# An attention stage: another issuer for the row maxima, another place for the q/k pieces, another order of transfers

## The chip, the cores and the metric

The kernel runs on one core of one Trainium2 chip. The metric is the device time of one execution in microseconds: 5389.76 us in the median of three runs of the kernel before (5382.87 to 5402.77). A program has five instruction streams: TensorE (PE, with its weight loads PEld), VectorE (DVE), ScalarE (ACT), GpSimd (POOL) and SyncE (SP). Each works in its own order, and they wait for each other by semaphores. DMAs are issued from one of these streams and run on shared DMA engines.

## The reference, cut to what matters

Each of 8 batch elements (1024 tokens, 256 channels) goes through attention with 16 heads of 16 channels, and then through two layers of windowed attention with an MLP. Only the first part is touched here.

```python
mod = (_silu(L0_c) @ L0_wmod).reshape(8, 6, 1, -1)
sa, ca, ga, sb, cb, gb = (mod[:, n] for n in range(6))     # ga, gb: at least 0.25 in size
h = _layernorm(x) * (1 + ca) + sa
q, k, v = heads(Wq, bq), heads(Wk, bk), heads(Wv, bv)
att = softmax(where(causal, q @ k.T / sqrt(d), -inf))
x = x + ga * ((att @ v) @ Wp + bp)                          # x1 in the kernel
h = _layernorm(x) * (1 + cb) + sb                           # f in the kernel
x = x + gb * ffn(h)                                         # two layers, untouched
```

## The kernel before

**Stages.** `modulation_stage` makes the rows `mod`. `attention_stage` goes through the 8 batch elements ("turns") and stores x1 and f of each in DRAM. Then `layer_stage` runs twice. Only `attention_stage` is changed.

**Turns, groups, steps.** The 16 heads are 4 groups of 4 heads. A group has 12 steps (`STEPS1`: the half of the queries, the block of 128 keys). A step makes scores of its key block for two pairs of heads, takes their exponentials on ScalarE and multiplies them with the values (`meet_values`, L924) one step later. The loop body of turn i runs groups 1, 2, 3 of turn i and then group 0 of turn i + 1; there are 7 bodies, after a lead with group 0 of turn 0 and before a closing part with groups 1 to 3 of the last turn.

**Two passes.** The softmax needs each row's maximum first. In a first pass (`first_pass`, L882) TensorE makes the scores, masks them, and VectorE takes row maxima (L1050), two units a step, some steps ahead of the second pass. In step 8 of a group TensorE turns the maxima of the next group (`turn_maxima`, L895), ScalarE rounds them to a high part (`maxima_high`, L742), and in step 9 VectorE makes the low part (`maxima_low`, L1065). Both parts lie in `m_part`. `pass_maxima` (L533) copies them by four small DMAs into extra rows of `q_st`, so that the second pass (`scores`, L907) subtracts the maxima within the product. TensorE waits for these four before the first score of a group: `pe.wait_ge(max_loaded[g].sem, max_loaded[g].at(a, NMAX))`.

**Preparing the next turn.** Between these, TensorE fills PSUM banks for the next turn: it turns x (`xT`, group 1, step 0), and projects q and k (`qk`, eight pieces: four matrices of 128 columns, two halves of the tokens each) and v. `PREP_AT` says in which group and step. ScalarE (`qk_high`, L717) and VectorE (`qk_low`, L1029) split each piece into a high and a low part in `qk_p`, which has one buffer for each parity of the matrix number. So the third matrix's first piece waits until the first matrix's parts are stored (`parts_stored`). SP stores them in DRAM (`store_parts`, L510) and loads them back in stacked form (`load_stacks`, L523: twelve DMAs of 128 KB for a group). All fills share three banks in turn, in one fixed order.

**Finishing a turn.** In group 0, the output is turned and projected (steps 3 to 7), gated and added to x1 by GpSimd; VectorE takes x1's statistics, and GpSimd modulates f (L634, L638, L641). SP stores x1 and f.

**Order on SP.** SP's stream is one hand-written order. In the body of turn a (`later_groups`) it goes: stacks of group 1, parts 2 and 3, maxima of group 3; stacks of 2, maxima of 0; stacks of 3, maxima of 1; store of x1; `begin_next` (load of x and `mod_in`, parts 0 and 1, stacks of 0); maxima of 2; store of f; load of `modb` and of x for x1.

## Time and profile before

| What | Value |
|---|---|
| Median of three runs | 5389.76 us (5382.87 to 5402.77) |
| The profiled execution | 5402.77 us, span 5400.6 us |
| TensorE busy | 4307.3 us, 80% |
| VectorE busy | 3296.9 us, 61% |
| ScalarE busy | 2603.0 us, 48% |
| GpSimd busy | 1863.4 us, 35% |
| Mean granted TensorE clock | 0.893 |
| DMA on the SP queue | 193.19 MB, 14.3% of 16 engines |

The span runs from the first to the last instruction; the profiled execution's own time is 2.2 us more. A wait in a row stands in brackets: how long the engine was idle before the instruction, and what ended it. A granted clock of 1.00 is 2.4 GHz, 0.50 is 1.2 GHz.

### The profile page before, as it was taken

Reading aid. Unit: us, or ns where it says so; the run is one execution under the profiler, and the core shown is the slowest. Engines: PE = TensorE matmul, PEld = TensorE weight load, DVE = VectorE, ACT = ScalarE, POOL = GpSimd, SP = SyncE. Lnnn points to the kernel's source line nnn. Section 1 sums busy time; section 2 is a strip of 40 time slices with the busy share of each in tenths; the row PEclk is TensorE's granted clock in tenths of the full one; section 3 lists DMA queues with packets and bytes.
Section 4 is the critical chain, followed back from the end, with each engine's and each line's share of the span. In section 5 each row is a group of like instructions: output and inputs, shape, how many; then the busy total and the mean of one; then the engine's idle time right before and its main releaser. Section 6 shows DMA issues by size and latency. Waiting matters only on the chain. (4 is left out here: it accounts for less than half of the span.)

```text
span 5400.6 us, 99884 instructions
## 1 busy us (share of the span) xinstructions
PE 4307.3 (80%) x33294; PEld 3127.9 (58%) x33294; DVE 3296.9 (61%) x7541; ACT 2603.0 (48%) x5522; POOL 1863.4 (35%) x1466
## 2 busy tenths in 40 slices
PE   4888889888958887887888878587878778787886
PEld 2444445444426666666666666466666666666665
DVE  5566667666737575565756657375756657565564
ACT  1454545454535454454545545354545445454453
POOL 2032223232314343333433334243434444343443
PEclk6899989998979899988989989798989989898998
DMA  5233342344220000000000000100000000000000
GB/s 130 66 69 81 98 99 67 86 96 96 51 74 11 13 11 14 14 11 14 11 13 13 12 16 11 63 13 22 11 20 17 16 21 16 20 18 16 22 13 19
DMA packets 148565, 200.27 MB, mean 37 GB/s; under 512 B 21708, under 2 KB 122536, under 8 KB 148016
## 3 DMA queue, kind: packets, MB, share of 16 engines
q1 hardware_dynamic: 148016, 193.19, 14.3%
q8 instruction: 315, 5.16, 0.4%
q14 instruction: 234, 1.92, 0.1%
HBM read 116.02 MB, written 67.68 MB: 34 GB/s over the span
## 5 line engine op out<-in xcount | busy, mean ns | idle before, releaser
L1598 POOL TENSOR_TENSOR b_e<-b_e,b_share 128x512 f32<-128x512 f32 (+1 forms) x512 | 529.7, 1035 | 1291.1 <-DVE b_share L2028 1290.9
L1050 DVE TENSOR_REDUCE a_mx<-a_ring 128x2 f32<-128x1024 f32 (+3 forms) x768 | 721.1, 956 | 335.5 <-PE a_ring L882 201.0
L728 ACT ACTIVATE a_e_t<-a_ring 128x1024 f32<-128x1024 f32 (+3 forms) x768 | 617.2, 810 | 625.1 <-PE a_ring L869 464.4
L1699 ACT ACTIVATE b_e<-b_e,b_bias 128x256 f32<-128x256 f32 (+1 forms) x1024 | 498.7, 488 | 615.7 <-DVE b_bias L2008 613.9
L1804 PE MATMUL b_bank_m<-b_h_t_hi,b_w_hi 128*128 128x256 f32 x1584 | 475.8, 300 | 95.3 <-issue 72.5
L1804 PE MATMUL b_bank_p<-b_wqkv_hi,b_turned_hi 128*128 128x512 f32 x768 | 375.8, 489 | 185.1 <-ACT b_qk L1671 140.7
L907 PE MATMUL a_ring<-a_q_st,a_k_st 50*128 50x512 f32 (+3 forms) x1536 | 351.3, 456 | 144.7 <-DMA a_q_st<-a_m_part 70.4
L1804 PE MATMUL b_bank_m<-b_h_t_lo,b_w_hi 128*128 128x256 f32 x1584 | 461.2, 291 | 0.0
L1804 PE MATMUL b_bank_m<-b_h_t_hi,b_w_lo 128*128 128x256 f32 x1584 | 460.6, 291 | 0.0
L2104 DVE SCALAR_TENSOR_TENSOR b_ag<-b_bank_m,b_b_c,b_ag 128x256 f32<-128x256 f32 x396 | 191.4, 483 | 401.0 <-ACT b_ag L1727 395.9
L2008 DVE CUSTOM_DVE_ANT_0 b_e<-b_bank_s,b_mask,b_scale_q 128x256 f32<-128x256 f32 (+1 forms) x1024 | 432.8, 460 | 0.0
L907 PEld LDWEIGHTS a_ring<-a_q_st,a_k_st 50*128 50x128 f32 x1536 | 151.2, 194 | 411.8 <-issue 228.7
L1804 PEld LDWEIGHTS b_bank_m<-b_h_t_hi,b_w_hi 128*128 128x128 f32 x1584 | 318.0, 201 | 111.6 <-issue 104.3
L1727 ACT ACTIVATE b_ag<-b_bank_m,b_b_c 128x256 f32<-128x256 f32 x396 | 188.2, 475 | 401.9 <-PE b_bank_m L1804 399.7
L882 PE MATMUL a_ring<-a_k_st,a_q_st 48*128 48x512 f32 (+3 forms) x1536 | 334.7, 433 | 55.9 <-ACT a_e_t L728 26.0
L1863 PE MATMUL b_bank_et<-b_ident,b_e 128*128 128x128 f32 x1920 | 346.8, 305 | 39.8 <-ACT b_e_t L1783 36.3
L924 PE MATMUL a_outp<-a_e_t,a_v_t 128*32 128x512 f32 (+3 forms) x3072 | 346.4, 525 | 9.7 <-ACT a_e_t L728 6.7
L1876 PE MATMUL b_bank_ot<-b_e_t,b_v 128*64 128x128 f32 x3840 | 352.4, 304 | 0.0
L1851 PE MATMUL b_bank_s<-b_k_hi,b_q_hi 64*128 64x256 f32 (+1 forms) x1024 | 202.9, 386 | 172.3 <-DVE b_bias L2008 115.4
L1804 PE MATMUL b_bank_p<-b_wqkv_hi,b_turned_lo 128*128 128x512 f32 x768 | 335.2, 436 | 0.0
L1804 PE MATMUL b_bank_p<-b_wqkv_lo,b_turned_hi 128*128 128x512 f32 x768 | 334.6, 436 | 0.0
L1615 POOL TENSOR_TENSOR b_hid_lo<-b_ag,b_hid_hi 128x768 fp32r<-128x768 f32 x132 | 237.7, 1822 | 267.6 <-ACT b_hid_hi L1735 267.6
(229 smaller groups left out, 10984.5 us busy)
## 6 DMA issues: line engine op xcount, KB each, us to landing
a_q_st<-a_parts_q SPq DMA_DIRECT2D x192, 128.0 KB, 4.9
a_k_st<-a_parts_k SPq DMA_DIRECT2D x192, 128.0 KB, 7.4
b_fl<-f_rows SPq DMA_DIRECT2D x72, 256.0 KB, 4.0
a_parts_q<-a_qk_p SPq DMA_DIRECT2D x16, 1024.0 KB, 4.0
a_parts_k<-a_qk_p SPq DMA_DIRECT2D x16, 1024.0 KB, 4.0
a_xl<-in_L_attn_x SPq DMA_DIRECT2D x9, 1024.0 KB, 5.3
f_rows<-b_fr SPq DMA_DIRECT2D x33, 256.0 KB, 2.1
b_x_l<-x_rows SPq DMA_DIRECT2D x33, 256.0 KB, 3.0
```

What stands on the lines that cost most here:

```text
L728: act.activation(e_t[:, step % 2, 2 * pair:2 * pair + 2, 0:cols], slot[:, :].rearrange("p (h t) -> p h t", h=2)[:, :, 0:cols], ACT.Exp).th ...
L882: mm = pe.matmul(slot[:, 512 * r:512 * r + cols], q_st[rows, 2 * g + pair, t * P:(t + 1) * P], k_st[rows, 2 * g + pair, 512 * piece:512 * ...
L907: mm = pe.matmul(slot[:, 512 * r:512 * r + cols], k_st[rows, 2 * g + pair, s * P:(s + 1) * P], q_st[rows, 2 * g + pair, lo:lo + cols], sta ...
L924: mm = pe.matmul(outp[32 * h:32 * h + VW, lo:512], v_t[:, s, 4 * g + h, :], e_t[:, (g * NSTEP + n) % 2, h, 0:512 - lo], start=(s == 0), st ...
L1050: dve.reduce_max(mx[:, g % 2, :, pair, piece, t:t + 1], slot[:, :].rearrange("p (r c) -> p r c", r=2)[:, :, 0:cols], AX.X)\
L1598: pool.tensor_tensor(weights, weights, share[:, pp, :].unsqueeze(2) .broadcast_to([P, 2, 2 * WIN - lo]), ALU.mult).then_inc(e_done.sem, 1)
L1615: pool.tensor_tensor(hid_p[1][:, ms, :], ag[:, ms, 0, :], hid_p[0][:, ms, :].bitcast(F32), ALU.subtract).then_inc(hid_lo.sem, 1)
L1699: ins = act.activation(weights, weights, ACT.Exp, scale=-1.0, bias=bias[:, pp, hh:hh + 1], accum_out=total[:, pp, hh:hh + 1])
L1804: mm = pe.matmul(out, lhs(a), rhs(b), start=(first and j == 0), stop=(last and j == 2))
L1863: mm = pe.transpose(slot[:, at:at + WIN], e[:, pp % E_RING, hh, b * WIN:(b + 1) * WIN], ident[:, :])
L1876: mm = pe.matmul(bank["ot"][D2 * hh:D2 * (hh + 1), p * WIN:(p + 1) * WIN], v[:, u % 3, 2 * p + hh, :], e_t[:, pp % 2, 2 * hh + b, :], star ...
L2008: dve.tensor_tensor_reduce(out=e[:, pp % E_RING, hh, lo:], in0=src[:, lo:2 * WIN], in1=mask[:, int(w > 0 and w % K_RING == 0), lo:], scale ...
```

## The change

It has four parts. (1) The eight q/k pieces stand in steps 1 to 8 of group 1; before, four stood in steps 1, 3, 5, 7 of group 1 and four in the same steps of group 2. (2) `pass_maxima` moves from SP to ScalarE: it is issued after the exponentials of step 9. (3) SP's stream becomes one body a turn: load `modb` and x for x1 (each behind the store of the turn before), load x and `mod_in`, store parts 0 and 1, load stacks 0, store parts 2 and 3, then the stacks of groups 1 to 3 as their places come free, store x1, store f. (4) ScalarE's inverse root for f and VectorE's x1 statistics come one step earlier.

```diff
--- before.py
+++ after.py
@@ -277,7 +277,7 @@
 
 PREP_AT = {(1, 0): [("xT", 0), ("xT", 1)]}
 for _n, (_m, _half) in enumerate((m, half) for m in (0, CK, 1, CK + 1) for half in range(2)):
-    PREP_AT[1 + _n // 4, 1 + 2 * (_n % 4)] = [("qk", _m, _half)]
+    PREP_AT[1, 1 + _n] = [("qk", _m, _half)]
 for _q, _at in enumerate(((3, 7), (3, 9), (3, 10), (0, 0))):
     PREP_AT[_at] = [("v", _q)]
 MATRICES = (0, CK, 1, CK + 1)
@@ -526,73 +526,43 @@
                 sp.wait_ge(values_met.sem, values_met.at(i, g * NSTEP))
                 sp.sem_inc(stacks_free.sem, 1)
 
-            def pass_maxima(g, a):
-                sp.wait_ge(max_taken.sem, max_taken.at(a, g + 1))
-                for r in range(2):
-                    for j in range(2):
-                        sp.dma_start(q_st[64 * r + KROWS + j:64 * r + KROWS + j + 1, 2 * g:2 * g + 2, :]
-                                     .rearrange("j p (b t) -> j (p b) t", t=P).bitcast(F32),
-                                     m_part[2 * TB * r:2 * TB * (r + 1), j, :].bitcast(F32))\
-                          .then_inc(max_loaded[g].sem, 16)
-
-            def load_rows(a):
-                sp.wait_ge(f_stored.sem, f_stored.at(a, 0))
-                sp.dma_start(modb[:, :, :].rearrange("p r c -> p (r c)"), mod_rows(a, 2, NMOD - 1))\
-                  .then_inc(mod_loaded.sem, 16)
-                sp.wait_ge(x1_stored.sem, x1_stored.at(a, 0))
-                sp.dma_start(x1[:, :, :], rows_of(x_in, a)).then_inc(xr_loaded.sem, 16)
-
-            def store_x1(a):
-                sp.wait_ge(x1_done.sem, x1_done.at(a, 2))
-                sp.dma_start(rows_of(x1_dram, a), x1[:, :, :]).then_inc(x1_stored.sem, 16)
-
-            def begin_next(a):
-                load_x(a + 2, (a + 2) % turns)
-                store_parts(0, a + 1)
-                store_parts(1, a + 1)
-                load_stacks(0, a + 1)
-
-            def later_groups(a, last=False):
-
-                scores_are_met(2, a)
-                load_stacks(1, a + 1)
-                store_parts(2, a + 1)
-                store_parts(3, a + 1)
-                pass_maxima(3, a)
-                scores_are_met(3, a)
-                load_stacks(2, a + 1)
-                pass_maxima(0, a + 1)
-                scores_are_met(4, a)
-                load_stacks(3, a + 1)
-                pass_maxima(1, a + 1)
-                store_x1(a)
-                if not last:
-                    begin_next(a + 1)
-                pass_maxima(2, a + 1)
-                sp.wait_ge(f_done.sem, f_done.at(a, 1))
-                sp.dma_start(rows_of(f_dram, a), f_t[:, :, :]).then_inc(f_stored.sem, 16)
-                load_rows(a + 1)
-
             store_parts(0, 0)
             store_parts(1, 0)
             load_stacks(0, 0)
             load_x(1, 1)
             store_parts(2, 0)
             store_parts(3, 0)
-            for g in range(1, G1):
-                load_stacks(g, 0)
-            pass_maxima(0, 0)
-            load_rows(0)
-            pass_maxima(1, 0)
-            begin_next(0)
-            pass_maxima(2, 0)
-            with sp.Fori(0, turns - 2) as i:
-                later_groups(i)
-            later_groups(turns - 2, last=True)
-            pass_maxima(3, turns - 1)
-            store_x1(turns - 1)
-            sp.wait_ge(end_done, 2)
-            sp.dma_start(rows_of(f_dram, turns - 1), f_t[:, :, :]).then_inc(f_stored.sem, 16)
+            load_stacks(1, 0)
+            load_stacks(2, 0)
+            load_stacks(LAST, 0)
+
+            def body(i, closing=False):
+                sp.wait_ge(f_stored.sem, f_stored.at(i, 0))
+                sp.dma_start(modb[:, :, :].rearrange("p r c -> p (r c)"), mod_rows(i, 2, NMOD - 1))\
+                  .then_inc(mod_loaded.sem, 16)
+                sp.wait_ge(x1_stored.sem, x1_stored.at(i, 0))
+                sp.dma_start(x1[:, :, :], rows_of(x_in, i)).then_inc(xr_loaded.sem, 16)
+                if not closing:
+                    load_x(i + 2, (i + 2) % turns)
+                    store_parts(0, i + 1)
+                    store_parts(1, i + 1)
+                    load_stacks(0, i + 1)
+                    store_parts(2, i + 1)
+                    store_parts(3, i + 1)
+                    for g in range(1, G1):
+                        scores_are_met(g + 1, i)
+                        load_stacks(g, i + 1)
+                sp.wait_ge(x1_done.sem, x1_done.at(i, 2))
+                sp.dma_start(rows_of(x1_dram, i), x1[:, :, :]).then_inc(x1_stored.sem, 16)
+                if closing:
+                    sp.wait_ge(end_done, 2)
+                else:
+                    sp.wait_ge(f_done.sem, f_done.at(i, 1))
+                sp.dma_start(rows_of(f_dram, i), f_t[:, :, :]).then_inc(f_stored.sem, 16)
+
+            with sp.Fori(0, turns - 1) as i:
+                body(i)
+            body(turns - 1, closing=True)
             sp.wait_ge(f_stored.sem, f_stored.at(turns, 0))
             sp.wait_ge(x1_stored.sem, x1_stored.at(turns, 0))
             sp.wait_ge(x_loaded.sem, x_loaded.at(turns, 1))
@@ -741,6 +711,15 @@
                         act.wait_ge(loaded.sem, loaded.at(a, NMAX if other < g else 0))
                     act.activation(m_part[:, 0, :], misc[0:4 * TB, 0:P], ACT.Copy).then_inc(max_hi.sem, 1)
 
+                def pass_maxima(g, a):
+                    act.wait_ge(max_taken.sem, max_taken.at(a, g + 1))
+                    for r in range(2):
+                        for j in range(2):
+                            act.dma_start(q_st[64 * r + KROWS + j:64 * r + KROWS + j + 1, 2 * g:2 * g + 2, :]
+                                          .rearrange("j p (b t) -> j (p b) t", t=P).bitcast(F32),
+                                          m_part[2 * TB * r:2 * TB * (r + 1), j, :].bitcast(F32))\
+                               .then_inc(max_loaded[g].sem, 16)
+
                 if mode == "lead":
                     inverse_root(act, chain, "x", 0)
                     for c in range(CK):
@@ -750,6 +729,7 @@
                             qk_high(("qk", m, half), 0)
                     inverse_root(act, chain, "x", 1)
                     maxima_high(0, 0)
+                    pass_maxima(0, 0)
                     act.wait_ge(lo_split, 1)
                 for g, a in groups(mode, i):
                     nxt, nxt_a = (g + 1) % G1, a + (g + 1) // G1
@@ -771,10 +751,12 @@
                                     high(what, yT_hi, i)
                             if (g, n) == (2, 9):
                                 inverse_root(act, chain, "x", i + 2)
-                            if (g, n) == (0, 11):
+                            if (g, n) == (0, 10):
                                 inverse_root(act, chain, "f", i)
                         if n == 8 and has_maxima(mode, g):
                             maxima_high(nxt, nxt_a)
+                        if n == 9 and has_maxima(mode, g):
+                            pass_maxima(nxt, nxt_a)
                 if mode == "closing":
                     copy_output(LAST, 1, i)
                     for c in range(CK):
@@ -1170,9 +1152,9 @@
                                 variances("x")
                             if (g, n) == (2, 11):
                                 nearer("x", i + 2)
+                            if (g, n) == (0, 8):
+                                x1_statistics(0, i)
                             if (g, n) == (0, 9):
-                                x1_statistics(0, i)
-                            if (g, n) == (0, 10):
                                 step(x1_statistics(1, i))
                                 variances("f")
                             if (g, n) == (0, 11):
```

SP's stream, before, from the store of the first matrix's parts to the store of f (`a_m_part` are the maxima, `a_max_taken` says that they are ready, `a_qk_split` that pieces are):

```order
L510 DMA a_parts_q<-a_qk_p 128x2x1024 [waits a_qk_split]
L509 REGISTER_ALU
L510 DMA a_parts_k<-a_qk_p 128x2x1024 [waits a_qk_split]
L516 ISA
L523 DMA a_q_st<-a_parts_q 16x2x1024 [waits a_parts_stored1,a_parts_stored0]
L523 DMA a_q_st<-a_parts_q 16x2x1024 x5
L523 DMA a_k_st<-a_parts_k 16x2x1024 x6
L530 REGISTER_ALU
L533 DMA a_q_st<-a_m_part 1x16x128 [waits a_max_taken]
L533 DMA a_q_st<-a_m_part 1x16x128 x3
L573 DMA f_rows<-a_f_t 128x8x256 [waits a_f_done]
```

After, the same two stores of parts stand behind the waits for the stores of f and x1, at the head of the body:

```order
L541 ISA [waits a_f_stored]
L541 DMA a_modb<-mod_rows 128x768
L544 ISA [waits a_x1_stored]
L544 DMA a_x<-in_L_attn_x 128x8x256
L501 ISA
L502 ISA [waits a_prep_full2]
L502 DMA a_xl<-in_L_attn_x 128x8x256
L503 ISA
L503 DMA a_mod_in<-mod_rows 128x512
L509 ISA
L510 DMA a_parts_q<-a_qk_p 128x2x1024 [waits a_qk_split]
```

The DMAs of the maxima are gone from this stream. The store of f is now the last DMA of the body, and the head of the next body waits for it.

ScalarE's stream, before, in steps 9 and 10 of group 1 (`a_e_t` are exponentials; each row's wait names the bank or product that it needs):

```order
L742 ACTIVATE a_m_part<-a_misc 32x128 [waits a_max_loaded3,a_max_loaded2]
L724 REGISTER_ALU
L726 REGISTER_ALU [waits a_s_full0]
L728 ACTIVATE a_e_t<-a_ring 128x2x384 [waits a_values_met]
L724 REGISTER_ALU
L728 ACTIVATE a_e_t<-a_ring 128x2x384 [waits a_s_full2]
L724 REGISTER_ALU
L726 REGISTER_ALU [waits a_s_full1]
L728 ACTIVATE a_e_t<-a_ring 128x2x256 [waits a_values_met]
```

After, the four DMAs stand between the exponentials of step 9 and those of step 10:

```order
L712 ACTIVATE a_m_part<-a_misc 32x128 [waits a_max_loaded3,a_max_loaded2]
L694 REGISTER_ALU
L696 REGISTER_ALU [waits a_s_full1]
L698 ACTIVATE a_e_t<-a_ring 128x2x384 [waits a_values_met]
L694 REGISTER_ALU
L698 ACTIVATE a_e_t<-a_ring 128x2x384 [waits a_s_full0]
L718 DMA a_q_st<-a_m_part 1x16x128 [waits a_max_taken]
L718 DMA a_q_st<-a_m_part 1x16x128 x3
L694 REGISTER_ALU
L696 REGISTER_ALU [waits a_s_full2]
L698 ACTIVATE a_e_t<-a_ring 128x2x256 [waits a_values_met]
```

ScalarE's stream, after, in steps 4 and 5 of group 1, where the second matrix's last and the third matrix's first piece stand:

```order
L681 REGISTER_ALU
L687 ACTIVATE a_qk_p<-a_ring,a_b_qk 128x512 [waits a_prep_full1]
L694 REGISTER_ALU
L698 ACTIVATE a_e_t<-a_ring 128x1024 [waits a_values_met,a_s_full2]
L694 REGISTER_ALU
L698 ACTIVATE a_e_t<-a_ring 128x1024 [waits a_s_full1]
L684 REGISTER_ALU [waits a_prep_full0]
L687 ACTIVATE a_qk_p<-a_ring,a_b_qk 128x512 [waits a_parts_stored0]
L694 REGISTER_ALU
```

The piece in step 5 waits for `a_parts_stored0`, the store of the first matrix's parts. Before, the piece in this step was the second matrix's first one, and the third matrix's came in group 2.

## Rows read from the trace of the kernel before

**Rows 1.** The page's engine table: busy us, share of the span, instructions.
```profile
PE 4307.3 (80%) x33294; PEld 3127.9 (58%) x33294; DVE 3296.9 (61%) x7541; ACT 2603.0 (48%) x5522; POOL 1863.4 (35%) x1466
```

**Rows 2.** Waits of TensorE, 130 to 1570 us: us in total, times, longest.
```profile
PE a_ring L907 <- DMA a_q_st<-a_m_part: 70.4, 11, 10.5
```

**Rows 3.** Timeline of SyncE's DMA issues, 700 to 800 us: start, us, line, tiles.
```profile
738.15 0.37 SPq L510 DMA_DIRECT2D a_parts_q<-a_qk_p  x1
752.76 0.36 SPq L510 DMA_DIRECT2D a_parts_k<-a_qk_p  x1
756.83 2.65 SPq L523 DMA_DIRECT2D a_q_st<-a_parts_q  x6
759.52 2.75 SPq L523 DMA_DIRECT2D a_k_st<-a_parts_k  x6
762.39 2.42 SPq L533 DMA_DIRECT2D a_q_st<-a_m_part  x4
```

**Rows 4.** The tile of the maxima, whole span: ns min/median/max, and landings in us.
```profile
L533 SPq DMA_DIRECT2D a_q_st<-a_m_part x128: 502/589/2025, 122.6 to 1510.2; - x128
...
DMA to landing us min/median/max: 1.8/1.9/8.6
```

**Rows 5.** Timeline of TensorE at group 2's start (two turns) and group 3's.
```profile
592.12 0.80 PE L907 MATMUL a_ring<-a_q_st,a_k_st 50*128 50x512 f32 x2 [9.62 <-DMA a_q_st<-a_m_part]
...
603.31 0.85 PE L924 MATMUL a_outp<-a_e_t,a_v_t 128*32 128x384 f32 x8
...
634.89 0.49 PE L907 MATMUL a_ring<-a_q_st,a_k_st 50*128 50x512 f32 x2
...
641.72 0.85 PE L924 MATMUL a_outp<-a_e_t,a_v_t 128*32 128x384 f32 x8
...
772.15 0.80 PE L907 MATMUL a_ring<-a_q_st,a_k_st 50*128 50x512 f32 x2 [10.55 <-DMA a_q_st<-a_m_part]
...
785.23 0.85 PE L924 MATMUL a_outp<-a_e_t,a_v_t 128*32 128x384 f32 x8
```

**Rows 6.** Windows: length, busy us of each engine (instructions), PEclk, DMA.
```profile
716.00:724.00 8.00, 5.79 (x37) 3.92 (x38) 2.92 (x6) 2.85 (x4) 7.25 (x7) 0.57 0.02 4
...
772.00:785.00 13.00, 12.77 (x68) 6.42 (x68) 5.14 (x5) 4.75 (x7) 2.23 (x2) 0.50 0.84 216
```

**Rows 7.** Timeline of TensorE, 788 to 791 us: a q/k piece.
```profile
788.85 0.50 PE L817 MATMUL a_ring<-a_h_hi,a_w_hi 128*128 128x512 f32 x1
...
790.45 0.50 PE L907 MATMUL a_ring<-a_q_st,a_k_st 50*128 50x512 f32 x2
```

**Rows 8.** Timeline of ScalarE and TensorE in the later half of group 1.
```profile
744.18 0.69 ACT L717 ACTIVATE a_qk_p<-a_ring,a_b_qk 128x512 fp32r<-128x512 f32 x1 [0.80 <-PE a_ring L817]
...
756.73 1.37 ACT L728 ACTIVATE a_e_t<-a_ring 128x768 f32<-128x768 f32 x2 [1.32 <-PE a_ring L869]
...
759.14 0.42 PE L882 MATMUL a_ring<-a_k_st,a_q_st 48*128 48x384 f32 x2
```

**Rows 9.** Timeline of ScalarE in group 3, step 10.
```profile
666.62 0.60 ACT L728 ACTIVATE a_e_t<-a_ring 128x512 f32<-128x512 f32 x1 [1.68 <-PE a_ring L869]
```

**Rows 10.** Timeline of GpSimd, 716 to 770 us.
```profile
716.75 9.63 POOL L634 TENSOR_SCALAR a_f_t<-a_x,a_f_aggr,a_f_rstd 128x256 f32<-128x256 f32 x8 [10.53 <-DVE a_f_rstd L158]
...
731.11 4.55 POOL L641 TENSOR_TENSOR a_f_t<-a_f_t,a_modb 128x2048 f32<-128x2048 f32 x1
```

**Rows 11.** DMA issues in four short stretches: KB each, median us to landing.
```profile
x_rows<-a_x SPq DMA_DIRECT2D x1, 1024.0 KB, 4.6
...
a_xl<-in_L_attn_x SPq DMA_DIRECT2D x1, 1024.0 KB, 5.3
...
a_parts_q<-a_qk_p SPq DMA_DIRECT2D x1, 1024.0 KB, 4.0
...
a_modb<-mod_rows SPq DMA_DIRECT2D x1, 384.0 KB, 4.4
```

## The prediction, made before the changed kernel had run

> **What bounds the kernel now.** I read the page first (engine table, costliest groups), then the list of waits of TensorE over the attention stage, then the timeline of one turn, engine by engine, and last the transfers. The diff touches only the attention stage; the two layer stages behind it are the same text, so I leave them at their present time. In the page TensorE is busy 80% of the span [rows 1], and in the attention stage the other three engines mostly wait for it. It pays for itself, except at one place: for a score product that reads `q_st` it waits 70.4 us in all, at most 10.5, for the DMA that carries the row maxima there [rows 2]. The timeline shows where. SyncE (SP) sends the second matrix's parts at 752.76, waits for them, issues the twelve stack loads of group 0 from 756.83 to 762.3, and only then the four maxima of group 2, at 762.39 [rows 3]. Without transfers ahead of them such maxima land in 1.8 or 1.9 us; the slowest here took 8.6 [rows 4]. So TensorE, which reached group 2 at 761.6, stands still for 10.55 us until 772.15 [rows 5]. Each of the 7 loop bodies has this wait once. It costs twice: after it TensorE runs with a granted clock of 0.50, the 1.2 GHz level, from 772 to 785 [rows 6]. From the first score product of group 2 to the value product of its third step (index 2), 785.23 - 772.15 = 13.1 us pass, and 603.31 - 592.12 = 11.2 in the turn before. The same stretch of group 3 takes 641.72 - 634.89 = 6.8 [rows 5], and the one q/k piece that group 2 has in it costs 790.45 - 788.85 = 1.6 [rows 7]. The low clock costs 12.15 - 8.4 = 3.7 us on average.
>
> **What goes.** The four maxima are now issued by ScalarE right after the exponentials of step 9, so no stack load stands ahead of them in their own queue. Four issues take 2.42 us on SP [rows 3]; from 757.5 they would be over by 759.9 and land by 761.8, when TensorE is at the boundary (or 1 us behind it, see below). What is late next is nothing: stacks of group 2 were loaded a group earlier. Removed: 70 us of waits and 7 x 3.7 = 26 us of low clock, together -96.
>
> Here a rule of the Trainium skill speaks against the change. In the trace, maxima behind twelve stack loads landed up to 8.6 us after issue [rows 4]. "DMA: Bandwidth & Descriptors", section "Issuing engines are not separate DMA queues", says that transfers of SP and ScalarE share the same 16 DMA engines and interleave, so a second issuer saves issue time only. The same page, "Queues, rings and completion order", says each DMA engine takes turns between the rings of the issuers. By the first a backlog would keep delaying the maxima, by the second a small transfer slips through. The trace has no DMA issued by ScalarE and can't decide it; the rival "maxima still late" below prices the first reading.
>
> **What ScalarE pays.** The four issues sit in its queue between exponential (9,1) and exponential (10,0), and behind them waits every later exponential. The pair (9,1), (10,0) starts at 756.73 and takes 1.37 together; TensorE's maxima product at 759.14 reuses the bank that (10,0) reads [rows 8]. If the issuing overlaps (9,1), (10,0), which takes 0.60 [rows 9], ends at 756.73 + 2.42 + 0.6 = 759.75, 0.6 late. If it starts after (9,1), at 757.5, it ends at 760.5, 1.4 late. I take 1.0. In group 3 ScalarE idles 1.68 us in that place, behind a projection of v [rows 9], and I count nothing. Groups 1, 2 and 0 of 7 bodies, one of the lead, two of the closing part: 24 x 1.0 = +24 us. The bounds are 0 (hidden as in group 3) and 2.42 each (58 us). An issue on ScalarE could also be dearer or cheaper than on SP; that is inside these ends.
>
> **What moves in group 1.** All eight q/k pieces now stand in steps 1 to 8 of group 1, not four there and four in group 2. Each costs TensorE 1.6 us [rows 7], in either place: no change in sum, but the piece of step 5 comes two pieces later, and it is now the first half of the third matrix, not of the second. It writes buffer 0 of `qk_p` again, so ScalarE waits until the parts of the first matrix are stored. In the kernel before, SP issued that store as soon as its pieces were ready, at 738.15 in the turn shown [rows 3]. Now SP's body starts with other things: it waits until f of the turn before is complete in DRAM, then issues `modb`, x for x1, x for the turn after next, `mod_in`, and only then that store.
>
> When is f complete? GpSimd's three modulating steps run from 716.75 to 731.11 + 4.55 = 735.7 [rows 10]. The x1 statistics move one step ahead, but their sum is the same; I let f come 1 us earlier against the loop's start: 734.7. The store of 1 MB alone takes 4.6 us [rows 11]: 739.4. Then `modb` 4.4 lands at 743.8. A load of x alone takes 5.3, of which 1.8 is what even 8 KB need [rows 4, 11], so 3.5 are transfer: the two end at 747.3 and 750.8. `mod_in` is a quarter of that size: 751.7. The store of parts takes 4.0 alone, so 2.2 more: 753.9, and with the issue gaps 754.1. ScalarE's piece of step 5 stands at 744.18 now [rows 8], with two more pieces ahead of it at 744.18 + 3.2 = 747.4. **A new stop of 6.7 us** follows. Behind it in ScalarE's queue stand the exponentials of step 6; TensorE gets two or three fills further and stops as well, since its next score bank is the one that this piece reads. Nothing hides it. The bounds: 5.4, if `modb` moves at x's rate (1.3 instead of 2.6), and 13.7, if each of the transfers pays its whole landing time; I take 6.7, as transfers of one queue do overlap in [rows 3] (issues 0.4 apart). Its clock: the stop of 4 us at the loop's end costs a clock of 0.57 from 716 to 724 [rows 6], the one of 10 us costs 3.7 us of time; in between I take 2.8. The first body has no f to wait for, so 6 bodies pay: 6 x 9.5 = +57 us.
>
> The remaining edits: ScalarE's inverse root of f comes a step earlier and VectorE's x1 statistics too. VectorE does the same work; its statistics now sit in step 8, where it has room, and what its variances delay in step 10 it wins in step 11. I count 0, bounds -1.5 to +1 a turn, -10 to +7 us.
>
> **Sum.** -96 + 24 + 57 = -15 us against the profiled execution's 5402.8, which is 5388. The median of the three runs shown is 5389.8, 13 lower, so the forecast is **5375 us**, -0.3%. I call a change of under 0.5% (27 us) no change, as a measurement here can't tell it well from none.
>
> **Rivals.** (A) No new stop: the first matrix's store is in DRAM before 747.4. It would need f stored by 732.7, or stores that run beside loads. Against it stand GpSimd's rows, which end at 735.7 before a store even starts. It gives 5375 - 57 = 5318. (B) Slower: the new stop grows, because five transfers behind one another on SP's queue each pay their landing. It decides from 13 us a turn: 13.7 instead of 6.7 is +42 and a clock as after the stop of 10 us another +5, so 5422, 0.6% above. For it speaks that `modb` takes 4.4 us for 384 KB, so not all of a landing is bytes; against it that issues on one queue overlap. (C) ScalarE pays 2.42 us in each of 31 groups, even where it idles: 75 instead of 24, so 5426. (D) The change doesn't do what it says: the maxima are still late behind SP's backlog, now of parts and stacks pushed back by the stop. With up to 8.6 us of landing some 4 of the 10 us stay: 7 x 4 and half the clock loss, +41, so 5416.
>
> **Chances.** Forecast 0.50; A 0.17; B 0.11; C 0.07; D 0.08; and 0.07 that issuing on ScalarE costs nothing (5351). Within the forecast the terms are uncertain by 10 to 15 us each, own range 5350 to 5402, and some of it lies beyond 0.5% faster. Faster by over 0.5%: A, the 0.07 and 0.05 of the forecast, 0.29. Slower by over 0.5%: B, C and a little of D, 0.20. The range for 8 in 10 goes from 5330, short of A, to 5425, with B.
>
> **What would show it.** Right: no wait of the L907 row's kind for the maxima over 2 us; DMA issues on ScalarE of 0.6 us, and steps 10 some 1 us longer in groups 1, 2 and 0; in bodies 2 to 7 a stop of TensorE of 5 to 9 us in the middle of group 1, ended by the q/k piece on ScalarE, none in body 1; the clock at half behind it. Wrong: no such stop (A), a stop over 12 us (B), maxima landing later than 4 us (D), or group lengths of the later groups that grow by 2 us and more (C).

## The result: slower by 1.65%, and what the profile after shows

The changed kernel takes 5482.49 us in the median of four runs (5463.68 to 5487.91), the kernel before 5388.40 beside it: a ratio of 1.0165, 95% interval 1.0133 to 1.0196, or +94 us. The forecast was 5375 with a range of 5330 to 5425. The time is outside it, on the side to which the forecast gave a chance of 0.20.

The profiled execution took 5489.2 us (before 5402.8). The last TensorE instruction of the attention stage ends at 1654.5 us, before at 1569.2, so 85 of the 86 us between the two executions lie there; the layer stages take 3833 us in the changed kernel and 3831 before.

The engine table of the changed kernel:

```profile
PE 4421.5 (81%) x33294; PEld 3182.8 (58%) x33294; DVE 3304.6 (60%) x7541; ACT 2602.7 (47%) x5522; POOL 1868.5 (34%) x1466
```

Beside [rows 1] only TensorE moves: as many instructions, 114 us more busy time. The others do what they did. An engine that is busy longer with the same work runs slower. One window over the whole attention stage says how much, here of the kernel before (length; busy us of PE, PEld, DVE, ACT, POOL with their instructions; granted clock; DMA share; GB/s):

```profile
60.00:1569.20 1509.20, 1275.53 (x11919) 688.20 (x11917) 947.90 (x1432) 720.29 (x988) 358.87 (x181) 0.89 0.36 82
```

And of the changed kernel, with four shorter windows that are used below:

```profile
60.00:1654.50 1594.50, 1383.19 (x11913) 738.50 (x11911) 952.41 (x1432) 716.11 (x988) 358.05 (x181) 0.82 0.36 78
974.00:984.00 10.00, 9.01 (x38) 4.63 (x38) 6.56 (x9) 4.84 (x6) 0.00 (x0) 0.66 0.85 144
1026.00:1034.00 8.00, 5.45 (x65) 2.59 (x61) 4.92 (x15) 3.67 (x8) 0.00 (x0) 1.00 0.03 6
1034.00:1042.00 8.00, 7.89 (x78) 3.81 (x78) 5.59 (x9) 4.28 (x7) 4.63 (x4) 0.61 0.34 61
1505.00:1520.00 15.00, 12.95 (x84) 5.62 (x82) 7.01 (x11) 5.15 (x7) 13.31 (x9) 0.50 0.01 2
```

TensorE is busy 107.7 us longer, and idle 22.4 us *less* (1509.2 - 1275.5 = 233.7 before, 1594.5 - 1383.2 = 211.3 after). So the balance of waits came out a little better than before; the forecast, too, had more waits going than coming. The whole loss, and more, is matmuls at the 1.2 GHz level: the mean clock of the stage fell from 0.89 to 0.82.

The Trainium skill, "TensorE: Matmul & The Clock Gate", section "Terms", puts the penalty of a gated clock at the throttled time times the share of pulses that is missing. An estimate by that page is that the stage lost 0.11 x 1509 = 166 us before and 0.18 x 1594 = 287 after, 121 more. TensorE's busy time in the trace grew by 108, so the two agree within what two digits of the clock can tell.

Waits of TensorE in the stage, changed kernel (us in total, times, longest):

```profile
PE a_ring L864 <- ACT a_e_t L698: 73.5, 114, 2.5
PE a_ring L889 <- DVE a_qk_p L1011: 40.3, 27, 5.9
```

The row of [rows 2] (70.4 us for the maxima) is gone; what is left of it is one wait of 4.8 us in the lead. In its place stand two rows: 73.5 us for exponentials (26.0 before, longest 0.6) and 40.3 us for q/k pieces. ScalarE's waits give the cause of both:

```profile
ACT a_e_t L698 <- issue: 53.5, 18, 3.7
ACT a_qk_p L687 <- DMA a_parts_q<-a_qk_p: 39.3, 6, 7.0
```

The second is the new stop of the forecast (39.3 us of ScalarE in 6 waits, 6.6 each; TensorE stops behind it for 4.9 to 5.9). The first is ScalarE issuing DMAs. Timeline of ScalarE at the end of group 2, changed kernel (start, us, line, tiles, idle before and what ended it):

```profile
1029.05 0.81 ACT L698 ACTIVATE a_e_t<-a_ring 128x768 f32<-128x768 f32 x1 [1.33 <-PE a_ring L851]
1029.76 0.20 ACT L656 ACTIVATE a_x_log<-a_x_var 128x8 f32<-128x8 f32 x1
1029.99 0.21 ACT L657 ACTIVATE a_x_rstd<-a_x_log 128x8 f32<-128x8 f32 x1
1030.00 2.99 ACTq L718 DMA_DIRECT2D a_q_st<-a_m_part  x4
1033.18 1.09 ACT L698 ACTIVATE a_e_t<-a_ring 128x512 f32<-128x512 f32 x2 [2.97 <-issue]
```

The issuing begins beside the running activation, but no exponential starts until 0.19 us after the last of the four. TensorE at the same place:

```profile
1033.83 0.44 PE L864 MATMUL a_ring<-a_k_st,a_q_st 48*128 48x384 f32 x2 [2.17 <-ACT a_e_t L698]
```

It finishes what it can, stands still for 2.17 us, and goes on. The windows above show what follows: granted clock 1.00 in the 8 us up to 1034, 0.61 in the 8 us behind. In the closing part, 1505 to 1520, it is 0.50 throughout. In the whole stage TensorE has 18 such stops of over 1.5 us ended by an exponential, 1.6 to 2.5 us each and 36.0 together: one in each group 1 and each group 2 of the seven bodies, three in group 0, one in the closing part.

### The profile page after: what moved, and what is told of

Its sections match the earlier page's. It is cut to its first block and busy times, and to the rows that moved or that the text cites. A ratio compares the mean times of both kernels' runs of the same rounds, so it can differ in the third digit from the quotient of the medians.

```text
span 5487.4 us, 99781 instructions
## 1 busy us (share of the span) xinstructions
PE 4421.5 (81%) x33294; PEld 3182.8 (58%) x33294; DVE 3304.6 (60%) x7541; ACT 2602.7 (47%) x5522; POOL 1868.5 (34%) x1466
## 5 line engine op out<-in xcount | busy, mean ns | idle before, releaser
L864 PE MATMUL a_ring<-a_k_st,a_q_st 48*128 48x512 f32 (+3 forms) x1536 | 367.4, 476 | 101.6 <-ACT a_e_t L698 73.5
L889 PE MATMUL a_ring<-a_q_st,a_k_st 50*128 50x512 f32 (+3 forms) x1536 | 381.9, 496 | 79.5 <-DVE a_qk_p L1011 40.3
L906 PE MATMUL a_outp<-a_e_t,a_v_t 128*32 128x512 f32 (+3 forms) x3072 | 388.3, 584 | 10.1 <-ACT a_e_t L698 7.5
L889 PEld LDWEIGHTS a_ring<-a_q_st,a_k_st 50*128 50x128 f32 x1536 | 170.4, 219 | 366.2 <-issue 192.4
L1845 PE MATMUL b_bank_et<-b_ident,b_e 128*128 128x128 f32 x1920 | 350.1, 307 | 39.3 <-ACT b_e_t L1765 35.6
```

Source lines behind the costliest of these rows:

```text
L864: mm = pe.matmul(slot[:, 512 * r:512 * r + cols], q_st[rows, 2 * g + pair, t * P:(t + 1) * P], k_st[rows, 2 * g + pair, 512 * piece:512 * ...
L889: mm = pe.matmul(slot[:, 512 * r:512 * r + cols], k_st[rows, 2 * g + pair, s * P:(s + 1) * P], q_st[rows, 2 * g + pair, lo:lo + cols], sta ...
L906: mm = pe.matmul(outp[32 * h:32 * h + VW, lo:512], v_t[:, s, 4 * g + h, :], e_t[:, (g * NSTEP + n) % 2, h, 0:512 - lo], start=(s == 0), st ...
L1845: mm = pe.transpose(slot[:, at:at + WIN], e[:, pp % E_RING, hh, b * WIN:(b + 1) * WIN], ident[:, :])
```

## The experiments

Each time is the median of 4 to 10 executions; the comparison is with the kernel before on the same chip in the same batch (5392.33, 5393.05, 5397.14 and 5393.48 us in the four batches). Differences below are differences to that.

**e1: the maxima issued by ScalarE, in the kernel before.** Part (2) of the change alone; stores, stacks and pieces stay.

```diff
             def pass_maxima(g, a):
...
+                pass
...
+                        if n == 9 and has_maxima(mode, g):
+                            pass_maxima(nxt, nxt_a)
...
```

> The kernel before with one part of the change: the maxima's four DMAs are issued by ScalarE in step 9, SP's order is otherwise that of before. Theory (the issuing on ScalarE is what costs): the wait of 10 us at group 2 goes (-70 us and its low clock), but steps 10 and 11 of groups 1 and 2 grow by 3 to 4 us each and TensorE runs at half clock behind them, so the gain is eaten: 5390 to 5440, not below 5380. Rival (issuing on ScalarE is cheap, the new stop and its consequences are the whole loss): as forecast, 1 us a group, about 5390 - 96 + 24 = 5320.

5409.15 us, ratio 1.0032 (1.0016 to 1.0048), +17. So this part alone loses, though it takes the wait of [rows 2] from 70.4 to 14.6 us. Waits and stage window of e1:

```profile
PE a_ring L888 <- ACT a_e_t L722: 54.4, 109, 2.7
...
PE a_ring L913 <- DMA a_q_st<-a_m_part: 14.6, 8, 3.2
```

```profile
60.00:1576.10 1516.10, 1325.36 (x11918) 712.03 (x11917) 949.78 (x1432) 718.90 (x988) 358.89 (x181) 0.87 0.37 82
```

TensorE is idle 190.7 us, 43 less than before, and busy 50 longer: the gain is overtaken by the clock.

The long stops behind the block, 2.2 to 2.7 us, are all in group 2 here. In group 1 the block starts together with the exponential, and TensorE loses only 0.68 us by it:

```profile
581.25 2.45 ACTq L742 DMA_DIRECT2D a_q_st<-a_m_part  x4
...
584.53 0.44 PE L888 MATMUL a_ring<-a_k_st,a_q_st 48*128 48x384 f32 x2 [0.68 <-ACT a_e_t L722]
```

It then waits 1.56 us for the maxima, which land late beside the stack loads, and from this wait on it runs at 0.50 (588 to 592 us). So what e1 loses to ScalarE's issuing has two sources, the block and the late maxima. In the changed kernel nothing waits for the maxima behind the lead, and the block is left alone.

**e5: the maxima on SP, one place earlier.** The kernel before with the maxima of group 2 issued ahead of the stack loads instead of behind them; nothing on ScalarE.

```diff
                 store_parts(1, a + 1)
+                pass_maxima(2, a)
                 load_stacks(0, a + 1)
...
-                pass_maxima(2, a + 1)
...
```

> The kernel before with one line moved: on SP the maxima of group 2 are issued before the twelve stack loads of group 0, not behind them. Theory: the wait of 10 us at group 2 goes without any cost on ScalarE: 70 us plus 26 us of low clock, about 5295. Rival: the stack loads, 2.4 us later and behind maxima that SP must wait for, become late and give part of it back: above 5330.

5304.05 us, 0.9841 (0.9824 to 0.9857), -88. This is the term "what goes" (-96) by itself. Waits and stage window of e5:

```profile
PE a_ring L883 <- ACT a_e_t L729: 26.4, 93, 0.7
```

```profile
60.00:1468.40 1408.40, 1233.60 (x11914) 666.40 (x11914) 947.96 (x1432) 719.34 (x988) 359.41 (x181) 0.94 0.40 88
```

e1 and e5 differ in who issues the maxima, and in the wait of 14.6 us that e1 keeps. Their distance is 105 us. In the profiled executions the two stages lie 107.7 apart: 91.8 of it are TensorE's busy time (1325.4 against 1233.6), 15.9 its idle time.

**e2: the changed kernel with the maxima back on SP.** Every other part stays.

```diff
+                    pass_maxima(2, i)
                     for g in range(1, G1):
                         scores_are_met(g + 1, i)
                         load_stacks(g, i + 1)
+                        pass_maxima((g + 2) % G1, i + (g > 1))
...
```

> The changed kernel with the maxima's four DMAs back on SP, each at its due place (group 2's behind the store of parts 3 and not behind stack loads). The new stop in step 5 of group 1 stays. Theory: ScalarE's gap of 3 us in steps 9 and 10 goes, and with it the half clock behind it: 80 to 130 us below the changed kernel, 5355 to 5400. Rival (the stop is the whole loss): 20 us below the changed kernel, about 5460.

5382.67 us, 0.9979 (0.9966 to 0.9992), -10. Against the +94 of the changed kernel, ScalarE's issuing costs 104 us, as in the pair e1 and e5. Waits and stage window of e2:

```profile
PE a_ring L893 <- DVE a_qk_p L1015: 41.9, 27, 7.2
PE a_ring L868 <- ACT a_e_t L714: 38.5, 107, 0.7
```

```profile
60.00:1549.00 1489.00, 1290.88 (x11919) 697.32 (x11917) 951.17 (x1432) 717.43 (x988) 359.26 (x181) 0.89 0.38 83
```

The maxima of group 2 stand behind the stack loads of group 0 and two stores in SP's stream here, other than the expectation has it; TensorE waits 9.2 us for maxima in 8 waits, at most 2.0, so the 104 us are net of this.

Of the 105.5 us between this stage and that of the changed kernel, TensorE's busy time takes 92.3 and its idle time 13.2. The new stop is here as well, untouched.

**e3: no stop in group 1.** The changed kernel with the wait for f's store, `modb` and x for x1 behind the first parts instead of ahead of them.

```diff
                     load_x(i + 2, (i + 2) % turns)
                     store_parts(0, i + 1)
                     store_parts(1, i + 1)
+                    load_rows(i)
...
```

> The changed kernel with the wait for f's store and the loads of modb and of x for x1 moved behind the stores of the first two matrices. Maxima stay on ScalarE. Both theories: the stop of 6.6 us in step 5 goes in six bodies. Worth 6 x 6.6 = 40 us, and up to 57 if its low clock goes as well: 5425 to 5445. If the loss of the changed kernel were the stop alone, this would be below the kernel before, 5390.

5446.64 us, 1.0101 (1.0081 to 1.0122), +54, so 40 less than the changed kernel. Its waits show no row for the q/k pieces but 7.7 us; that for exponentials is as large as in the changed kernel:

```profile
PE a_ring L869 <- ACT a_e_t L703: 75.7, 121, 2.8
```

Both losses are there independently, and the larger is ScalarE's.

**e4: the eight pieces in group 1 alone.** The kernel before with the one line of `PREP_AT`.

```diff
-    PREP_AT[1 + _n // 4, 1 + 2 * (_n % 4)] = [("qk", _m, _half)]
+    PREP_AT[1, 1 + _n] = [("qk", _m, _half)]
```

> The kernel before with one part of the change: all q/k pieces in steps 1 to 8 of group 1; SP's order and the maxima on SP as before. Theory: the pieces themselves cost the same in either group; the second matrix's parts are ready three steps earlier, so SP's stack loads of group 0 go out earlier and the maxima of group 2 stand behind them for less: some of the 10 us wait goes, and the lead, whose pieces now alternate between three banks, is 8 to 11 us shorter: 5290 to 5350. Rival: pieces in every step make TensorE wait for VectorE and ScalarE: above 5390.

5323.24 us, 0.9866 (0.9849 to 0.9882), -70: an edit to which the forecast gave nothing in itself. Two things do it. The second matrix's parts are ready three steps earlier, so the stack loads go out earlier and are over some 9 us before the maxima of group 2 are due; before, these followed them at once [rows 3]. SyncE in one turn of e4:

```profile
711.25 4.07 SPq L523 DMA_DIRECT2D a_k_st<-a_parts_k  x6
724.07 2.42 SPq L533 DMA_DIRECT2D a_q_st<-a_m_part  x4
```

Of the wait of [rows 2] 3.3 us are left behind the lead, in 3 waits. And the lead gets shorter. VectorE's row for the pieces in the lead, before, and what VectorE waited for (us, times):

```profile
L1029 DVE SCALAR_TENSOR_TENSOR a_qk_p<-a_ring,a_b_qk,a_qk_p x8: 749/750/751, 62.5 to 87.1; 128x512 fp32r<-128x512 f32 x8
...
  ACT a_qk_p L717: 23.1, 8
```

The same in the changed kernel:

```profile
L1011 DVE SCALAR_TENSOR_TENSOR a_qk_p<-a_ring,a_b_qk,a_qk_p x8: 750/751/751, 60.3 to 71.1; 128x512 fp32r<-128x512 f32 x8
...
  ACT a_qk_p L687: 7.7, 6
```

Before, the first starts at 62.5 and the last at 87.1, a piece each 3.5 us; after, 60.3 to 71.1, one each 1.5. The fixed order gives each fill one of three banks. With two steps from piece to piece, all eight had the same bank in the lead, too, where nothing stands between them; with one step they take turns. That the bank is the cause is read from the order and these rows; no run changed it alone.

**e6: both, the maxima on SP and no stop.** e2 with the edit of e3.

```diff
                     store_parts(1, i + 1)
+                    load_rows(i)
                     load_stacks(0, i + 1)
...
```

> The changed kernel with both repairs: maxima on SP (e2) and f's wait and its loads behind the stores of the first two matrices (e3). If the two costs are separate, it lies 36 to 50 us below e2, 5333 to 5347; with the clock undisturbed in group 1 nearer to e5, 5310. If it stays near e2's 5383, something else holds group 1.

5371.68 us, 0.9957 (0.9941 to 0.9972), -21, only 12 less than e2 where e3 had given 40. Waits of e6:

```profile
PE a_ring L898 <- DMA a_q_st<-a_m_part: 14.0, 7, 3.2
```

With the stop, the maxima of group 2 had time; without it TensorE is at group 2 while they are still behind the loads. A smaller copy of the wait of [rows 2] is back. But the busy time does not fall: TensorE is busy 1294.7 us in the stage (60 to 1529 us), 3.8 more than in e2.

**e7: the four DMAs spread out on ScalarE.** e1 with one behind each of four exponentials, from (9,1) to (11,0).

```diff
                             exponentials(g, n, pair, a)
+                            if has_maxima(mode, g) and 0 <= 2 * n + pair - 19 < 4:
+                                pass_maxima(nxt, nxt_a, 2 * n + pair - 19)
...
```

> As e1 (maxima on ScalarE, SP's order of before), but the four DMAs are issued one at a time, behind the exponentials (9,1), (10,0), (10,1) and (11,0). Theory: what costs is one block of 3 us in ScalarE's stream, which lets TensorE stop for 2 us and brings the half clock; pieces of 0.6 us fit into ScalarE's idle time: 60 us or more below e1, 5320 to 5350. Rival: each issue holds ScalarE (drained and restarted) and costs the same wherever it is: about e1's 5409.

5388.24 us, 0.9987 (0.9975 to 0.9998), -5, 22 less than e1. It lies between its two expectations and doesn't decide the question. The waits for exponentials are small again, but the last DMA goes out two steps later and the maxima are late:

```profile
PE a_ring L915 <- DMA a_q_st<-a_m_part: 55.1, 26, 7.1
PE a_ring L890 <- ACT a_e_t L722: 26.6, 95, 0.6
```

**e8: e5 with all pieces in group 1** (the edit of e4). The maxima of group 2 stay ahead of the store of f, but now stand behind the stacks of group 0 and the stores of all four parts. Against the kernel before:

```diff
                 load_stacks(0, a + 1)
+                store_parts(2, a + 1)
+                store_parts(3, a + 1)
+                pass_maxima(2, a)
...
```

> e5 (maxima of group 2 ahead of the stack loads) together with the change's placement of all q/k pieces in group 1; on SP the stacks of group 0 and the parts 2 and 3 are then issued before the maxima of group 2, the wait for f stays behind them. Expected: e5's 5304 minus the 8 to 11 us of the lead, 5290 to 5300. If the pieces in every step disturb group 1: above 5304.

5334.95 us, 0.9905 (0.9885 to 0.9926), -58. It is 12 above e4 and 30 above e5 by these differences; the gains of the two do not add. Behind the lead it waits 6.1 us for the maxima, in 8 waits, which is too little to explain it; why it is above e4 stays open.

**e9: two and two.** e5 with the first two of each group's maxima DMAs on SP and the other two on ScalarE, in one block at the place of e1. It asks what e7 left open: is it ScalarE issuing at all, or the length of the block?

```diff
-                for r in range(2):
+                for r in range(1):
...
+                def pass_maxima(g, a):
+                    act.wait_ge(max_taken.sem, max_taken.at(a, g + 1))
+                    for r in range(1, 2):
...
```

> Between e5 (four maxima DMAs on SP, 5304) and e1 (all four on ScalarE, 5409): two on each. If the cost goes with ScalarE's issue time, it is half: about 5357. If it comes from TensorE's stop and the half clock behind it, the block of 1.5 us instead of 3 lets TensorE stop for less than 1 us and the clock stays up: 5305 to 5330.

5308.60 us, 0.9837 (0.9818 to 0.9856), -89: the same as e5. Two issues in each group cost nothing that these runs can measure, four cost 105 us. The timeline of ScalarE in group 1 of e9:

```profile
538.53 0.81 ACT L729 ACTIVATE a_e_t<-a_ring 128x768 f32<-128x768 f32 x1 [1.32 <-PE a_ring L882]
538.53 1.41 ACTq L749 DMA_DIRECT2D a_q_st<-a_m_part  x2
540.12 0.60 ACT L729 ACTIVATE a_e_t<-a_ring 128x512 f32<-128x512 f32 x1 [0.79 <-issue]
```

And TensorE there:

```profile
539.39 0.44 PE L895 MATMUL a_ring<-a_k_st,a_q_st 48*128 48x384 f32 x2 [0.22 <-ACT a_e_t L729]
```

The block is 1.41 us instead of 2.99, 0.81 of it beside an exponential; the next one starts 0.79 late, and TensorE, which is some fills ahead, does not notice: in e9 it has no stop of over 1.5 us that an exponential ends. The clock goes with it. Windows of 8 us that begin 3 us after the issuing in groups 1, 2, 3 and 0 of one turn, changed kernel:

```profile
994.37:1002.37 8.00, 7.43 (x68) 4.34 (x68) 3.27 (x5) 3.66 (x6) 0.00 (x0) 0.53 0.09 26
1033.00:1041.00 8.00, 7.07 (x74) 3.92 (x78) 4.59 (x9) 4.82 (x8) 3.63 (x4) 0.67 0.22 47
1070.57:1078.57 8.00, 8.00 (x99) 5.62 (x92) 5.56 (x7) 4.13 (x7) 0.00 (x0) 1.00 0.17 39
1115.40:1123.40 8.00, 4.60 (x54) 2.72 (x54) 3.43 (x12) 2.40 (x7) 3.18 (x3) 0.64 0.03 7
```

The same four places in e9:

```profile
541.53:549.53 8.00, 7.69 (x86) 4.04 (x85) 6.01 (x8) 4.94 (x8) 0.00 (x0) 1.00 1.08 139
583.46:591.46 8.00, 7.46 (x88) 3.78 (x84) 6.29 (x10) 5.23 (x8) 5.53 (x5) 1.00 0.59 91
616.92:624.92 8.00, 8.00 (x99) 5.62 (x92) 5.56 (x7) 3.98 (x7) 0.00 (x0) 1.00 0.15 36
661.33:669.33 8.00, 4.08 (x50) 2.32 (x50) 5.07 (x22) 2.45 (x6) 2.80 (x3) 0.86 0.33 109
```

Groups 1 and 2 run at 0.53 and 0.67 behind four issues and at 1.00 behind two, and in the first of these windows TensorE gets through 86 matmuls instead of 68. Group 3 runs at 1.00 in both: there ScalarE has idle time at this place [rows 9]. In all seven bodies groups 1 and 2 show 0.51 to 0.67 in the changed kernel and 1.00 in e9. Group 0 tells less, as its window also holds the stop at the loop's end. These two kernels differ in more than the two DMAs; e1, which is nearer to e9, has 0.68 to 0.88 in group 1 and 0.52 to 0.61 in group 2.

**e10: the statistics alone, on top of e5.** Part (4).

```diff
-                            if (g, n) == (0, 11):
+                            if (g, n) == (0, 10):
                                 inverse_root(act, chain, "f", i)
...
-                            if (g, n) == (0, 9):
+                            if (g, n) == (0, 8):
                                 x1_statistics(0, i)
-                            if (g, n) == (0, 10):
+                            if (g, n) == (0, 9):
```

> e5 with the change's smallest part alone: x1's statistics and the inverse root for f one step earlier. From the traces of the changed kernel: step 10 of group 0 grows by 0.9 us and step 11 shrinks by 0.6, so +2 us in seven bodies, 5306, not to be told from e5. If VectorE's fuller step 9 starts a half clock: above 5320.

5317.78 us, 0.9855 (0.9831 to 0.9878), -79. That is 9 above e5, and the intervals overlap. TensorE waits 35.6 us for VectorE's row maxima in 52 waits, longest 1.8, where e5 has 28.9 in 51, longest 1.3: a small cost of VectorE's fuller step would look like this, but these runs don't show it clear of noise.

**e11: SP's order of the change with the pieces in their old places.** Maxima on SP and part (4) as in e2; but the maxima of group 2 stand ahead of the stacks of group 0, and parts 2 and 3, which are ready later, are stored behind the stacks of group 1. Against e2's body:

```diff
+                    pass_maxima(2, i)
                     load_stacks(0, i + 1)
-                    store_parts(2, i + 1)
-                    store_parts(3, i + 1)
-                    pass_maxima(2, i)
                     for g in range(1, G1):
                         scores_are_met(g + 1, i)
                         load_stacks(g, i + 1)
+                        if g == 1:
+                            store_parts(2, i + 1)
+                            store_parts(3, i + 1)
...
```

> SP's order of the change (f's wait and the loads of modb, x and mod_in ahead of the first matrix's store) with the q/k pieces where they were before, four in group 1 and four in group 2; maxima on SP, group 2's ahead of the stack loads; statistics as in the change. Theory: the stop in group 1 needs both, the late store and the third matrix's piece in step 5 of the same group; here that piece comes 25 us later, so there is no stop: 5300 to 5320, like e5. Rival: the late store itself delays the stacks and the maxima of group 2, and TensorE waits at group 2: above 5340.

5319.83 us, 0.9860 (0.9838 to 0.9881), -77, with no stop in group 1. So the order on SP alone makes no stop, and the pieces alone (e4) make none: it takes both. The third matrix's piece has to come early *and* the first matrix's store has to stand behind the wait for f's store, `modb` and the load of x for x1; with these three behind it (e3) the stop is gone, though the other load of x and `mod_in` still stand ahead.

**e12: two and two in the changed kernel.** The edit of e9 on e2.

```diff
-                for r in range(2):
+                for r in range(1):
...
+                    for r in range(1, 2):
...
```

> The changed kernel with two of the four maxima DMAs on ScalarE and two on SP; pieces, SP's order, statistics and the stop in group 1 as in the change. Theory: as from e5 to e9, half of the issues cost nearly nothing, so it lies at e2's time (all four on SP, 5383), 5375 to 5400, some 90 us below the changed kernel. Rival: in the changed kernel ScalarE has less room, the cost is linear: about 5433.

5373.97 us, 0.9961 (0.9946 to 0.9977), -20. It is 114 below the changed kernel, though ScalarE still issues half of the maxima, and 10 below e2, with overlapping intervals. So in the changed kernel, too, a block of two DMAs costs nothing that can be measured and a block of four costs 104 us. No wait of TensorE for an exponential exceeds 1.1 us here. Behind the block in group 2 the clock is 1.00 in all seven bodies. In group 1 it is 1.00 in five of them; in the first two it is 0.65 and 0.63, and there the longest wait ahead of the fall is 0.66 us, for the maxima (ending at 214.30; 0.33 for an exponential, ending at 211.40, is the other in the first body). So long stops are not the only thing behind which the clock falls.

## Why the prediction was wrong, point by point

The runs lay out a whole way from before to after: e5 -88, e10 +9, e11 +2, e2 +68, the changed kernel +104; in all +94 (the terms are rounded). The forecast had -96 for the wait, 0 for the statistics, 57 for the stop and 24 for ScalarE. The step from e11 to e2 is the stop together with the pieces' new places and two moves in SP's order.

**The wait that goes: right.** It was priced at 96 us, and e5 gains 88. The cause was as read from [rows 3]: twelve stack loads ahead of four small DMAs of one queue.

**What ScalarE pays: this step failed.** The forecast took 1.0 us in 24 groups, 24 us, with a bound of 58; the runs say 104 and 105. Two things in it were off. First, the size of the stop. The forecast let the block start beside exponential (9,1) or right behind it, last 2.42 us, and delay TensorE's next product by 0.6 to 1.4. Where the block starts with the exponential (group 1 of e1, 2.45 us) TensorE loses 0.68, as reckoned. But in the changed kernel it lasts up to 3.6 us and starts late beside the exponential or behind it: in group 2 the inverse root of x stands between, with 2.99 us in the turn shown. ScalarE's 18 waits behind it are 3.0 us on average (53.5 / 18), and TensorE's 18 stops 2.0 (36.0 / 18). Where the block is short the stop vanishes, so the cost is no straight line in the number of DMAs: two cost nothing, four 104. Second, and this is the larger: nothing was added for the clock. Against e2, TensorE's idle time grows by 13 us net, as other waits shrink while it runs slower; the other 92 us are its matmuls at the 1.2 GHz level behind these stops. The forecast had read this effect in [rows 6] and priced it behind two other waits, but not behind this one.

Rival C (ScalarE pays 2.42 us in all 31 groups, 75 us) had the sign but neither the place nor the mechanism: group 3 has no stop and a clock of 1.00, and where it is paid, it is mostly clock.

**The new stop in group 1: right in place and cause, a little long for TensorE.** The forecast said 6.7 us in six bodies. ScalarE in step 5 of group 1, changed kernel:

```profile
973.47 0.69 ACT L687 ACTIVATE a_qk_p<-a_ring,a_b_qk 128x512 fp32r<-128x512 f32 x1 [6.62 <-DMA a_parts_q<-a_qk_p]
```

SyncE ahead of it:

```profile
955.52 0.40 SPq L561 DMA_DIRECT2D f_rows<-a_f_t  x1
960.16 0.37 SPq L541 DMA_DIRECT2D a_modb<-mod_rows  x1
960.72 0.39 SPq L544 DMA_DIRECT2D a_x<-in_L_attn_x  x1
961.46 0.37 SPq L502 DMA_DIRECT2D a_xl<-in_L_attn_x  x1
962.02 2.27 SPq L503 DMA_DIRECT2D a_mod_in<-mod_rows  x1
964.42 0.44 SPq L510 DMA_DIRECT2D a_parts_q<-a_qk_p  x1
```

The store of f takes 4.6 us until `modb` may go, as [rows 11] had it, and the parts go out at 964.42 behind five others. TensorE stops for 5.51 us until 975.00 (4.9 to 5.9 in the six bodies, none in the first), and the window 974 to 984 behind it has a clock of 0.66: half clock for a part of it, as forecast. The price of 57 us is less sure than its length: e3 takes 40 away with the stop, e11 and e2 stand 68 apart (with 8 us gained in the lead to be added to this), e6 gets back only 12 against e2, with late maxima in place of the stop. So the stop itself is worth 12 to 40 us in these runs, and the rest of the 68 is not explained by it: e6 has neither this stop nor an issue on ScalarE and is still 56 above e11. Rivals A (no stop) and B (over 12 us) are false.

**The pieces, 0 us: missed.** The forecast counted TensorE's 1.6 us for each and saw no change in the sum. It did not look at the banks in the lead (which ends at 168.5 us instead of 176.8) nor at SP, where this edit alone removes all but 3.3 us of the wait for the maxima (e4, -70). Part (2) would have removed that wait anyway; but on top of e5 the same pieces cost 30 us (e8), and this, too, the forecast had at nothing.

**The statistics, 0 us, bounds -10 to +7.** +9 with overlapping intervals: no contradiction, and no proof.

**Rival D (maxima still late): false.** After the lead there is no wait for them. The tile of the maxima in the changed kernel, first over the whole span, then from 130 to 1655 us, behind the lead's first ones:

```profile
L718 ACTq DMA_DIRECT2D a_q_st<-a_m_part x128: 510/611/1537, 111.1 to 1589.3; - x128
...
DMA to landing us min/median/max: 1.8/2.2/10.7
...
DMA to landing us min/median/max: 1.8/2.2/3.5
```

Before, the slowest took 8.6 us [rows 4].

**What a backlog does to a DMA of another issuer.** The forecast set two readings of the Trainium skill, "DMA: Bandwidth & Descriptors", against each other, and both have a part. In the lead, with SP's stacks in flight, a small transfer from ScalarE took 10.7 us instead of 1.8, so it does not slip through. In e1, beside the stacks of group 0, the slowest of each four took 5.0 to 5.9, where behind them on SP the slowest had taken 7.2 to 8.6. The four starts hold ScalarE for 2.4 to 3.6 us, 0.61 each in the median, while a DMA lands in a median of 2.2. The Trainium skill, "DMA: Bandwidth & Descriptors", section "Issuing engines are not separate DMA queues", also says that the time a sequencer needs to start a DMA is usually small beside the DMA itself; here the trace disagrees, as one start takes over a quarter of that time and four take more than all of it.

**What stays open.** How the 92 us of slow clock divide over the groups that had a stop and those that only inherit the low clock was not separated. Nor is it known here what decides that the clock falls: it fell behind single stops of 1.6 us and more, twice in e12 behind waits of no more than 0.66 us, and not behind 0.22 and 0.41 in e9. And why the new places of the pieces cost 30 us on top of e5 (e8), and e6 stays 56 above e11, no run explains.

The best of these kernels is the one-line edit e5, 5304 us, 1.6% faster than before, with e9 no different from it. It takes the gain of 88 us and has neither the stop nor ScalarE's block.

## What to carry to other kernels

Ahead of moving work onto an engine that feeds TensorE, compare the length of the whole block (every DMA start counts, about 0.6 us each) and the moment at which it starts with the slack that TensorE has at that place. Where TensorE does not stop, the move was free here; where it stopped, the low clock behind the stops cost more than the stops themselves (92 us of slower matmuls against 36 us of stops). Price the clock behind every stop in the sum, not only behind the ones that the trace of before happens to show. And before giving a DMA another issuer, look at what stands ahead of it in its own queue: here moving it up within that queue took the whole gain.

## What the runs showed of the hardware that had not been expected

- ScalarE's DMA starts begin while its activation before them is still running, and hold back the next one: median 0.61 us each (0.51 to 1.54), the next exponential 0.19 us after the last.
- Stops of 1.6 to 2.5 us in an otherwise dense stream were followed by a granted clock of 0.51 to 0.67 over the next windows of 8 us (groups 1 and 2 of the changed kernel); stops of 0.22 and 0.41 in the same groups of e9 by 1.00; but waits of 0.33 and 0.66 in two bodies of e12 by 0.50.
- The cost of issuing is no straight line: two DMAs a group cost nothing that could be measured (e9 against e5, e12 against e2), four 105 and 104 us.
- A small DMA from ScalarE's queue is held up by large ones of SP's queue, though less than behind them: the slowest of four 5.0 to 5.9 us against 7.2 to 8.6, and 1.8 alone.
